# A graph-attention layer with residual and row norm: x and beta added by accumulating DMAs instead of VectorE

**Trace summary.** How to read it: one execution, slowest core, us unless ns; L and a number is a source line. 1 busy time by engine, 2 the same in 40 slices (tenths; PEclk the granted TensorE clock), 3 DMA queues, 4 the chain that set the end, 5 groups by cost and what they waited for, 6 DMA issues and landing times.

```text
span 1556.2 us, 73181 instructions
## 1 busy us (share of the span) xinstructions
PE 1250.1 (80%) x33296; PEld 1205.2 (77%) x33296; DVE 1422.1 (91%) x2286; ACT 1263.9 (81%) x1393; POOL 359.9 (23%) x294
## 2 busy tenths in 40 slices
PE   3499878978698887978889886888969797787970
PEld 2499877978697886978779786888869797777970
DVE  1599999999999999999999999999999999999995
ACT  1799988889788987989889897888979898787940
POOL 1002222222213212222312321222231322221221
PEclk9799998999899998999999999998989999898995
DMA  9325444454354544455345445445435443533111
GB/s 155 60 67 95 72 75 81 91 111 70 66 91 64 104 71 78 85 89 105 46 98 96 86 70 94 67 86 111 72 64 93 69 90 66 97 44 77 44 43 35
DMA packets 146307, 123.61 MB, mean 79 GB/s; under 512 B 72256, under 2 KB 136768, under 8 KB 145984
## 3 DMA queue, kind: packets, MB, share of 16 engines
q0 software_dynamic: 33792, 33.56, 25.2%
q1 hardware_dynamic: 111648, 84.10, 17.6%
q10 hardware_dynamic: 544, 1.05, 0.2%
HBM read 202.31 MB, written 17.04 MB: 141 GB/s over the span
## 4 chain that ended last, share of the span: by engine, by line
DVE 56%; issue 22%; POOL 12%; PE 5%; ACT 3%; DMA 1%; SPq 0%; DVEq 0%; POOLq 0%; ACTq 0%
DVE gn L471 14%; DVE gn L476 6%; POOL r_head L321 5%; POOL s_head L318 5%; DVE vh L589 4%; PE acc L721 4%; DVE v L582 3%; DVE att L562 3%; DVE att L522 2%; DVE att L596 2%; DVE xr L557 2%; DVE bn_row L567 2%; ACT s L392 2%; DVE s_head L543 2%; DVE u_sb L506 2%
## 5 line engine op out<-in xcount | busy, mean ns | idle before, releaser
L721 PEld LDWEIGHTS acc<-vh,gn 128*128 128x128 fp8e4 x32768 | 1121.5, 100 | 269.8 <-issue 254.1
L721 PE MATMUL acc<-vh,gn 128*128 128x65 f16 x32768 | 1137.9, 197 | 236.4 <-DVE gn L476 129.3
L392 ACT ACTIVATE s<-sbc,lc 128x1024 int8<-128x1024 f32 x1024 | 1087.9, 1142 | 127.8 <-DVE gn L471 126.5
L471 DVE TENSOR_TENSOR gn<-s,m 128x2048 uint16<-128x2048 uint16 x256 | 311.5, 1217 | 7.6 <-ACT s L392 7.6
L476 DVE TENSOR_TENSOR gn<-gn,m 128x2048 uint16<-128x2048 uint16 x256 | 312.4, 1220 | 2.4
L312 POOL TENSOR_SCALAR m_head<-s_head 128x8 f32<-128x8 f32 x64 | 19.6, 307 | 888.3 <-DVE s_head L534 887.6
L321 POOL TENSOR_TENSOR r_head<-s_head,exponent 128x8 f32<-128x8 f32 x64 | 138.7, 2167 | 5.3
L703 PE MATMUL hp<-wa,xT 128*128 128x264 f32 x448 | 126.5, 405 | 0.3 <-ACT hs L359 0.2
L318 POOL TENSOR_SCALAR s_head<-s_head 128x8 f32<-128x8 f32 x64 | 106.2, 1659 | 25.5 <-DVE s_head L543 24.8
L547 DVE TENSOR_TENSOR att<-att,r_head 128x512 f32<-128x512 f32 x64 | 44.1, 688 | 57.5 <-POOL r_head L321 57.5
L582 DVE TENSOR_TENSOR v<-hb,er 128x520 f32<-128x520 f32 x128 | 84.0, 698 | 8.5
(11 more groups left out here) (53 smaller groups left out, 633.8 us busy)
## 6 DMA issues: line engine op xcount, KB each, us to landing
m<-in_adjT POOLq DMA_DIRECT2D x64, 512.0 KB, 8.8
sbc<-scratch_rows SPq DMA_DIRECT2D x64, 512.0 KB, 6.5
xr<-in_x SPq DMA_DIRECT2D x64, 256.0 KB, 5.7
out<-att SPq DMA_DIRECT2D x16, 1024.0 KB, 5.0
xT<-in_xT SPq DMA_DIRECT2D x56, 256.0 KB, 3.0
gn<-in_xT ACTq DMA_DIRECT2D x2, 512.0 KB, 5.2
gn<-in_xT SPq DMA_DIRECT2D x2, 512.0 KB, 22.1
wa<-in_W SPq DMA_DIRECT2D x2, 128.0 KB, 6.6
```

The lines of the kernel that those rows point to most:

```text
L392: ins = act.activation(s8[:, n % S_SLOTS, j, :], sbc[:, k % SBC_SLOTS, :], ACT.Sign, bias=nd, scale=-1.0)
L471: dve.tensor_tensor(u16(gn[:, n % GN_SLOTS, 0, :, :]), u16(s8[:, n % S_SLOTS, :, :]), u16(mask_of(n)), ALU.bitwise_and).then_inc(and_made, 1)
L721: ins = pe.matmul(out[:, f * E1:(f + 1) * E1], mask, vh[:, h, j, f, part, :], start=(j == 0 and it % 3 == 0 and f == 0 and part == 0), sto ...
```

**Old kernel.**

- time, median of 3 runs: 1557.23 us (1556.56 to 1558.07)
- the profiled execution: 1558.4 us, span 1556.2 us
- VectorE (DVE) busy: 1422.1 us, 91%
- ScalarE (ACT) busy: 1263.9 us, 81%
- TensorE (PE) busy: 1250.1 us, 80%
- GpSimd (POOL) busy: 359.9 us, 23%
- chain that ended last: DVE 56%, issue 22%, POOL 12%
- VectorE idle before the multiplication by r (L547), for GpSimd's r_head: 57.5 us, 43 times
- L557 (x + beta) and L562 (att + x), 64 times each: 43.8 us each
- DMA queue of GpSimd (software): 33.56 MB, 25.2% of 16 engines' span

**Task.**

```python
h = einsum('bnd,hde->bhne', x, W)
e_src = einsum('bhne,hte->bhtn', h, a_src); e_dst = einsum('bhne,hte->bhtn', h, a_dst)
weight = sum over t of (adj == t + 1) * (e_src[:, :, t, :, None] + e_dst[:, :, t, None, :])
weight = where(adj == 0, -1e9, leaky_relu(weight, 0.01))
dst = einsum('bhij,bhje->bhie', softmax(weight, -1), h) + bias
out = relu(dst) + h
out = (out - mean) / sqrt(var + 1e-6) * ln_gamma + ln_beta      # over e, for each head
out = out.transpose(0, 2, 1, 3).reshape(B, N, D)
return layernorm(x + out)                                       # over D, eps 1e-5
```

**Patch.** The two VectorE operations a unit that add beta to x and the sum to `att`, and the loads of x, are removed. For each half batch GpSimd now issues two accumulating DMAs of 1 MB into `att`: x from DRAM, and, when that has landed, beta from a DRAM copy of its broadcast rows, which is written once at the start. The multiplications by r and gamma move from the third to the fourth quad of the unit's turn; row moments, row scale, finish and store move about five quads later, and the loop is two quads longer (TAIL 22).

```diff
-        xr = sb("xr", [P, 2, IT, E])
...
-        TAIL = 20
+        TAIL = 22
...
-            def load_residual(k):
-                h, slot = k % H, k % 2
-                if k >= 2:
-                    sp.wait_ge(z_made, k - 1)
-                sp.dma_start(xr[:, slot, :, :], x_t[:, k // H, :, h * E:(h + 1) * E]).then_inc(xr_in[slot], 16)
...
+            sp.wait_ge(gamma_in, 48)
+            sp.dma_start(io["beta_rows"], beta_bc[:]).then_inc(beta_in, 16)
...
-                if c == 2 and 0 <= k - 1 < U:
-                    load_residual(k - 1)
...
-                if n % 16 == 0 and n >= 32:
-                    store_out((n - 32) // 16)
+                if n % 16 == 5 and n >= 37:
+                    store_out((n - 37) // 16)
...
+            def add_x(r):
+                pool.wait_ge(norm_step, 4 * r + 4)
+                pool.dma_start(att[:, r % 2, :, :], x_t[:, r, :, :], accum_op=ALU.add).then_inc(x_added[r % 2], 16)
+
+            def add_beta(r):
+                pool.wait_ge(x_added[r % 2], (r // 2 + 1) * 16)
+                if r == 0:
+                    pool.wait_ge(beta_in, 16)
+                src = io["beta_rows"].unsqueeze(1).to_broadcast([P, IT, D])
+                pool.dma_start(att[:, r % 2, :, :], src, accum_op=ALU.add).then_inc(beta_added[r % 2], 16)
...
-                if n % 16 == 12 and n >= 28:
-                    row_scale((n - 28) // 16)
+                if n % 16 == 11 and n >= 27:
+                    add_x((n - 27) // 16)
+                if n % 16 == 14 and n >= 30:
+                    add_beta((n - 30) // 16)
+                if n % 16 == 1 and n >= 33:
+                    row_scale((n - 33) // 16)
...
-            def add_beta(k):
-                dve.wait_ge(xr_in[k % 2], (k // 2 + 1) * 16)
-                x_k = xr[:, k % 2, :, :]
-                dve.tensor_tensor(x_k, x_k, over_t(head_of(beta_bc, k % H)), ALU.add).then_inc(xb_made, 1)
-
-            def add_x(k):
-                dve.wait_ge(norm_step, k + 1)
-                dve.wait_ge(xb_made, k + 1)
-                dve.tensor_tensor(att_of(k), att_of(k), xr[:, k % 2, :, :], ALU.add).then_inc(z_made, 1)
-
             def row_moments(r, t0, t1):
-                dve.wait_ge(z_made, 4 * r + 4)
+                dve.wait_ge(beta_added[r % 2], (r // 2 + 1) * 16)
...
-                if c == 3 and 0 <= k - 2 < U:
-                    add_beta(k - 2)
-                if c == 2 and 0 <= k - 3 < U:
+                if c == 3 and 0 <= k - 3 < U:
                     normalise(k - 3)
...
-                if c == 2 and 0 <= k - 3 < U:
+                if c == 3 and 0 <= k - 3 < U:
                     gain(k - 3)
...
-                if c == 2 and 0 <= k - 3 < U:
-                    add_x(k - 3)
...
-                if n % 16 in (11, 12) and n >= 27:
-                    half = n % 16 == 12
-                    row_moments((n - 27) // 16, 4 * half, 4 * half + 4)
-                if n % 16 in (14, 15) and n >= 30:
-                    half = n % 16 == 15
-                    finish_rows((n - 30) // 16, 4 * half, 4 * half + 4)
+                if n % 16 in (0, 1) and n >= 32:
+                    half = n % 16 == 1
+                    row_moments((n - 32) // 16, 4 * half, 4 * half + 4)
+                if n % 16 in (3, 4) and n >= 35:
+                    half = n % 16 == 4
+                    finish_rows((n - 35) // 16, 4 * half, 4 * half + 4)
...
+    io["beta_rows"] = nc.dram_tensor("scratch_beta", (P, D), F32, kind="Internal").ap()
```

More of the change, by code:

```diff
@@ L159, in main_path @@
         att_made = sem("att_made")
-        xr_in = [sem(f"xr_in{i}") for i in range(2)]
-        xb_made = sem("xb_made")
+        beta_in = sem("beta_in")
+        x_added = [sem(f"x_added{i}") for i in range(2)]
+        beta_added = [sem(f"beta_added{i}") for i in range(2)]
         o_made = sem("o_made")
@@ L170, in main_path @@
         norm_made = sem("norm_made")
-        z_made = sem("z_made")
         bn_made = sem("bn_made")
```

**Effect.** Run time went down by 4.9%.

The kernel after takes 1479.3 us (median of four runs, 1478.15 to 1485.15) against 1557.16 us before: ratio 0.9507, 95% interval 0.9482 to 0.9532, or 78 us less.

What follows compares the result with a forecast made beforehand. The prediction took VectorE to bound the kernel where the change acts (busy 1422.1 of 1556.2 us). Its terms summed as 1557 - 77 - 45 + 35 + 20 = 1490 us, range 1445 to 1560.

Steps and rivals of the forecast that it cites:

- The two operations taken from VectorE, 77 us: On VectorE, removing the additions of x and beta saves 1.20 us a unit, 77 us over 64 units.
- The wait for r, 45 us: At VectorE's multiplication by r, one quad later, about 45 of 57.5 us waiting for GpSimd goes.
- I let about 35 us of the gain turn into waits for ScalarE and TensorE: Where values are projected, the next limit is close, so about 35 us of the gain becomes waits for these engines.
- Inside the loop they hide: Between last gain and row moments, a half batch's two additions take 20 us against 27 us of five quads.
- The end, 20 us: At the kernel's end the last pair of additions stands bare and adds about 20 us.
- the 10 us for an addition: Estimated time of one accumulating 1 MB DMA, beside a 512 KB cast load of 8.8 us and 1 MB store of 5.0.
- The way to slower: Accumulating 1 MB DMAs take twice the estimate or more; VectorE stands 23 us each half batch; some 1800 us; slower 0.18.

**Why the prediction was right in the sum, and wrong in two terms.**

**The main cause.** The kernel became 78 us faster because VectorE, which sets the pace, lost two operations a unit: its busy time fell by 79.8 us. When two spare operations of the same size were put back into the kernel after, and nothing else, it took 1547.7 us, so that 68.4 of the 78 us were gone again. The other two effects, less wait for r and a new wait for beta's DMA, nearly cancel: 39.4 us less and 35.4 us more.

**The two operations taken from VectorE, 77 us.** Right. The forecast took the distance of two starts, 0.60 us, and not the record of 0.69 us. The busy time, in which overlaps count once, fell by 79.8 us.

**The wait for r, 45 us.** The forecast let 45 us of VectorE's wait for r go, because r is used one quad later. Nearly right in size: 57.5 us became 18.1 us. With the multiplications by r and gamma and the addition of x one quad later, and nothing else changed, the kernel took 1513.3 us, 43 us less than before. With x and beta added by DMA but r and gamma still in the old quad, it took 1495.9 us, 61 us less. Together the two parts give 78 us and not 104, for beside the DMAs the later quad is worth only 17 us: part of the time that it saves is then waited away for beta. That the two parts do not add up was not in the forecast.

**"I let about 35 us of the gain turn into waits for ScalarE and TensorE".** This term was mis-sized: VectorE's two waits for ScalarE in the loop grew from 13.2 to 20.2 us, by 7 us, and it has no large wait for TensorE. The forecast saw TensorE busy 12.00 of 12 us and ScalarE 11.63 us in one stretch and took that for a limit close by; ScalarE, though, had no more to spare in the stretch held against it (0.34 us against 0.37). The limit was not reached: with the two DMAs left out (x and beta not added) the kernel went on to 1441.9 us, and VectorE still waited only 17.4 us in those two places. The chain that ended last could have misled in the same way: it shows VectorE at 32% and TensorE at 34% after the change, while adding work to VectorE still counts nearly one to one.

**"Inside the loop they hide".** The forecast set the 20 us of two additions against the 27 us of five quads and so let VectorE wait for beta at the end alone. This step failed, by 16.0 us in eight half batches. Its two figures were right. In the half batch at 800 us, x's addition was issued at 799.20 us and VectorE was ready for the moments at 825.76 us, 27 us later; and the additions take 9.8 and 9.7 us, against an estimate of 10. But the forecast let the second follow the first at once, and it followed 18.6 us after it. In GpSimd's program the issue stood behind the head mean and head scale of two other units, although x had landed 11.1 us after its issue, 7.5 us earlier. So beta landed after 18.6 + 10.1 us, 2.1 us too late:

```profile
...
825.08 0.68 DVE L530 SCALAR_TENSOR_TENSOR att<-u_sb,rden 128x512 f32<-128x512 f32 x1
827.85 1.41 DVE L565 BATCH_NORM_STATS2 bn_row<-att 128x6 f32<-128x256 f32 x4 [2.09 <-DMA att<-scratch_beta]
...
```

These are rows of VectorE's timeline in the kernel after; the moments (L565) start when beta has landed. With beta's issue one quad earlier in GpSimd's program, ahead of these small steps, the kernel took 1466.3 us, and the profiled execution has no wait for beta inside the loop.

**The end, 20 us.** Right: the last pair of additions stands bare, and VectorE waits 19.4 us for it.

**The sum.** 1490 us was forecast and 1479.3 measured. The 28 us too many for ScalarE and TensorE outweigh the 16 us too few for beta in the loop; the other terms change it by some 3 us. So that the sum came within 11 us is partly luck: two errors of opposite sign. So is the 10 us for an addition, which rested only on two transfers of other kinds. The way to slower, an addition of 1 MB that takes twice the estimate, did not come: 9.8 us. Its price was also added up wrongly: twice the estimate is 40 us for two additions and not 50, and at 16 us each they pass the 27 us by 5, which over 16 half batches is 80 us of the 122 saved.

**What stays open.** The later row norm and the two more quads of the loop were not changed alone. From the kernel with the later quad alone (1513.3 us) to the one with the additions left out (1441.9 us) VectorE lost 79.3 us of work and the time fell by 71.4 us; the 8 us between can lie in them or in other waits.

**What to carry to other kernels.**

Here VectorE was busy nine tenths of the span, and its operations counted nearly whole (68.4 us of time for 76.8 us of work), though other engines looked full in some stretches. In such a kernel ask what that engine itself waits for, not how busy its neighbours are. When work moves to a DMA, count from the place of its issue in the program of the engine that issues it: two transfers that would hide can come late because the second stands behind another unit's small steps. Before adding up the gains of two parts of a change, see whether the first takes away the wait in which the other one was hidden.

**What the runs showed of the hardware that was not expected.**

**The longest of the small GpSimd operations end where VectorE leaves a gap.** GpSimd's head scale (L322, before L318) works on 8 elements a partition; its mean was 1.66 us before and 2.82 us after, with or without the DMAs, and single ones took 0.20 to 5.20 us. (The profile calls spans on GpSimd rough.) In the kernel after one of them runs from 811.12 to 815.10 us. VectorE's timeline there:

```profile
...
810.96 1.22 DVE L484 TENSOR_TENSOR gn<-gn,m 128x2048 uint16<-128x2048 uint16 x1
812.09 1.22 DVE L492 TENSOR_TENSOR met_adj<-met_adj,m 128x2048 uint16<-128x2048 uint16 x1
813.23 0.69 DVE L546 TENSOR_TENSOR att<-att,m_head 128x512 f32<-128x512 f32 x1
813.83 1.22 DVE L479 TENSOR_TENSOR gn<-s,m 128x2048 uint16<-128x2048 uint16 x1
815.08 1.22 DVE L484 TENSOR_TENSOR gn<-gn,m 128x2048 uint16<-128x2048 uint16 x1
...
```

Each operation starts before the one ahead of it has ended, but for the last: L479 ends at 815.05 us and L484 starts at 815.08 us. GpSimd's operation ends at that gap. All 22 that took 4.0 us or more in this kernel end 0.06 us after such a gap began; 25 shorter ones, of 1.1 and 2.2 us, end while VectorE's records overlap. In the kernel with x and beta added by DMA and r and gamma in the old quad, where VectorE stood from 825.21 us on to wait for r, one ended there, at 822.43 + 2.84 = 825.27 us:

```profile
...
822.43 2.84 POOL L322 TENSOR_SCALAR s_head<-s_head 128x8 f32<-128x8 f32 x1 [0.39 <-DVE s_head L551]
825.36 1.66 POOL L325 TENSOR_TENSOR r_head<-s_head,exponent 128x8 f32<-128x8 f32 x1
...
```

How much VectorE waits in all does not decide it; which of the neighbouring operations do was not tested apart. The head scale and the power behind it (L325) took 3.83 us together on average before, 4.36 us in the kernel just named, and 5.09 us after. With the later quad alone VectorE waited least of these four (68.8 us), and the two took 4.34 us:

```profile
...
L321 POOL TENSOR_TENSOR r_head<-s_head,exponent 128x8 f32<-128x8 f32 x64 | 154.3, 2411 | 5.3
L318 POOL TENSOR_SCALAR s_head<-s_head 128x8 f32<-128x8 f32 x64 | 123.7, 1932 | 24.8 <-DVE s_head L543 24.1
...
```

In the half batch at 800 us of the kernel after the two took 6.6 us, and beta's issue stood behind them. The Trainium skill says in "SBUF — State Buffer", section "Who interferes with whom", that a VectorE instruction with two inputs in SBUF contends with a GpSimd instruction that reads SBUF. These rows agree, 3.98 us beside a train of such operations; no run here takes the inputs of VectorE apart, so the cause is inferred.

**An addition of 1 MB took about as long as two stores of 1 MB.** In the kernel after 1 MB added into SBUF lands in 9.8 and 9.7 us, and 1 MB stored from it in 5.1 us. The additions are issued by GpSimd and the stores by SyncE, and they run in opposite directions, so no run shows what the adding itself costs. GpSimd spends 1.63 and 1.61 us on an issue of the first kind. A mask whose load it issues right behind an addition lands late: these 27 took 13.2 to 16.8 us, the 30 other masks of the loop 7.8 to 11.1 us, and the median of all, 13.4 us, lies between the two kinds.
